# GpSimd takes the last three steps of batch 1's warped blocks, and the score maxima are turned in halves

### Which function is being tuned?

```python
x = x + attn(warp(x, shift, angle))        # warp: rigid transform of each batch's 1024 x 256 image, 4-tap bilinear
x = x + moe(reaction_diffusion(x))         # 8 experts, the best 2 per row, 256 -> 1024 -> 256

# attn: 16 heads of 16, causal
scores = where(causal, Q @ K.T / 4, -1e5)
out = softmax(scores) @ V                  # then WO, summed over heads, plus 16 * bO
```

### What does the change do?

Three things change.

- **`finish` moves to POOL.** `add_up` ends with the three operations that DVE did, waits for all eight hats, and from block 2 on waits, ahead of the last one, until DVE has read the turn of the block that used the same buffer. `FINISH_AT`, `late_summed` and `late_dve` go, and so does the wait for `late_mixed` in `gather`, since POOL itself has finished that block. DVE waits for `late_mixed` of 2 once, before it clears `z`.
- **Hats and turns are placed anew.** Blocks 4 to 7 get their hats 2 steps earlier, and the turns of blocks 2 to 7 come 1 or 2 steps earlier (block 4's from group 1 to the last step of group 0). The projections stay.
- **The maxima.** PE turns both halves of `max_parts` (two transposes of 128x32) side by side into a PSUM bank as soon as the group's last pair has been read; DVE takes the larger of the two there, writes it to PSUM, and makes the three parts from it with the sign changed on the way. `negate`, `neg_max` and `neg_rows` go. The use is counted as read only after the split. `turn_max` becomes the first use of step 8; in groups 4 and 5 it was behind two pairs.

```diff
-HATS_AT = {4: (0, 5), 5: (0, 10), 6: (1, 3), 7: (1, 8)}
-FINISH_AT = {2: (0, 2), 3: (0, 7), 4: (1, 0), 5: (1, 5), 6: (1, 10), 7: (2, 3)}
-TURN_AT = [(0, 0), (0, 1), (0, 3), (0, 8), (1, 1), (1, 6), (1, 11), (2, 4)]
+HATS_AT = {4: (0, 3), 5: (0, 8), 6: (1, 1), 7: (1, 6)}
+TURN_AT = [(0, 0), (0, 1), (0, 2), (0, 6), (0, 11), (1, 4), (1, 10), (2, 2)]
...
-                    at[TURN_STEP].append(("turn_max", 0, n + 1))
+                    at[TURN_STEP].insert(0, ("turn_max", 0, n + 1))
...
-                for d in (1, 2, 0):
-                    if d == 0 and k >= 2:
-                        pool_hold(late_mixed, k - 1)
+                for d in range(3):
...
-                g_.sem_inc(late_summed, 1)
+                pool.wait_ge(late_hats_steps, k * 8 + 8)
+                steps.do(g_.tensor_tensor(t[0], t[0], late_hats[u][1], ALU.mult))
+                steps.do(g_.tensor_tensor(t[0][:, 0], t[0][:, 0], t[0][:, 1], ALU.add))
+                if k >= 2:
+                    pool.wait_ge(max_read, USE_OF["turn_w", k - 2, 1] + 1 + 2)
+                steps.do(g_.tensor_tensor(late_warped[u], t[0][:, 0], t[0][:, 2], ALU.add))
+                g_.sem_inc(late_mixed, 1)
...
-                    pe.wait_ge(neg_ready, m + 1)
-                    ins = t_.transpose(bank[0:HG * SB, 0:P], neg_max, ident)
+                    pe.wait_ge(max_read, USE_OF["pair", LAST_PAIR, m] + 1 + 2 if m else CHUNKS + 2)
+                    for k in range(2):
+                        ins = t_.transpose(bank[0:HG * SB, k * P:(k + 1) * P], max_parts[:, k], ident)
...
-                    if i == LAST_PAIR:
-                        dve.wait_ge(max_read, use + 3)
-                        negate(m)
...
-                    v.tensor_copy(nr, bank[0:HG * SB, 0:P]).then_inc(max_read, 1)
-                    dve.wait_ge(max_read, use + 3)
-                    if not isinstance(n, int) or n:
+                    if n:
                         dve.wait_ge(neg_in, n * 48)
-                    st.do(v.tensor_copy(parts_[:, 0], nr))
-                    st.do(v.tensor_tensor(nr, nr, parts_[:, 0], ALU.subtract))
-                    st.do(v.tensor_copy(parts_[:, 1], nr))
-                    v.tensor_tensor(parts_[:, 2], nr, parts_[:, 1], ALU.subtract).then_inc(neg_parted, 1)
+                    st.do(v.reduce_max(most, both_, AX_X))
+                    st.do(v.tensor_scalar(parts_[:, 0], most, -1.0, None, ALU.mult))
+                    st.do(v.scalar_tensor_tensor(out=rest, in0=most, scalar=-1.0, in1=parts_[:, 0], op0=ALU.mult,
+                                                 op1=ALU.subtract))
+                    st.do(v.tensor_copy(parts_[:, 1], rest))
+                    v.tensor_tensor(parts_[:, 2], rest, parts_[:, 1], ALU.subtract).then_inc(neg_parted, 1)
+                    dve.wait_ge(neg_parted, n + 1)
+                    dve.sem_inc(max_read, 1)
...
-            finish(1)
+            dve.wait_ge(late_mixed, 2)
             steps.do(v.memset(z, 0.0))
```

More of the change, by code:

```diff
@@ L395, in build @@
         late_taps_in = [sem(f"late_taps_in{u}") for u in range(3)]
-        late_summed = sem("late_summed")
-        late_dve = sem("late_dve")
         late_hats_steps = sem("late_hats_steps")
@@ L419, in build @@
         max_steps = sem("max_steps")
-        neg_ready = sem("neg_ready")
         neg_parted = sem("neg_parted")
@@ L937, in steep_gather @@
                 steep_block(pool, 1, SB + k, k % 2, k // 2, late_taps[u], late_slow[u], land)
-            SUM_STEPS = 5
+            SUM_STEPS = 8
             def add_up(k):
@@ L1708, in largest @@
                 return v.reduce_max(part[:, 2 * pair:2 * pair + 2, qb], psum[:, first:first + 2, 0:keys], AX_X)
[L1710 to L1719, removed]
             def values_out(bank, b, j):
@@ L1777, in _ @@
             dve.wait_ge(xwT_done, SB + 2)
-            finish(0)
             for i, (pair, r) in enumerate(ALL_PAIRS):
@@ L1784, in _ @@
             lg, hot_1, hot_2, cand, both, pos = (rt[:, i] for i in range(6))
-            def negate(n):
-                Steps(dve, max_steps, n * 4).do(v.tensor_tensor(neg_max, max_parts[:, 0], max_parts[:, 1], ALU.max))
-                v.tensor_scalar(neg_max, neg_max, -1.0, None, ALU.mult).then_inc(neg_ready, 1)
             def side(what, i, m):
@@ L1820, in side @@
                     largest(at, pair, r).then_inc(max_read, 1)
-                    if i == LAST_PAIR:
-                        dve.wait_ge(max_read, use + 3)
-                        negate(m)
                 elif what == "turn_max":
-                    st = Steps(dve, max_steps, n * 4 + 1)
-                    nr, parts_ = neg_rows[0:HG * SB], neg_parts[0:HG * SB]
-                    v.tensor_copy(nr, bank[0:HG * SB, 0:P]).then_inc(max_read, 1)
-                    dve.wait_ge(max_read, use + 3)
-                    if not isinstance(n, int) or n:
-                        dve.wait_ge(neg_in, n * 48)
-                    st.do(v.tensor_copy(parts_[:, 0], nr))
-                    st.do(v.tensor_tensor(nr, nr, parts_[:, 0], ALU.subtract))
-                    st.do(v.tensor_copy(parts_[:, 1], nr))
-                    v.tensor_tensor(parts_[:, 2], nr, parts_[:, 1], ALU.subtract).then_inc(neg_parted, 1)
+                    st = Steps(dve, max_steps, n * 4)
+                    parts_ = neg_parts[0:HG * SB]
+                    both_ = bank[0:HG * SB, 0:2 * P].rearrange("p (k q) -> p q k", k=2)
+                    most, rest = (bank[0:HG * SB, k * P:(k + 1) * P] for k in (2, 3))
+                    if n:
+                        dve.wait_ge(neg_in, n * 48)
+                    st.do(v.reduce_max(most, both_, AX_X))
[6 more added lines that the diff above has]
+                    dve.sem_inc(max_read, 1)
                 elif what == "sum":
@@ L1960, in homes @@
                            float(S // 2 + b * S + P), ALU.add)
-            negate(0)
             side("turn_max", 0, 0)
-            finish(1)
+            dve.wait_ge(late_mixed, 2)
             steps.do(v.memset(z, 0.0))
@@ L2036, in _ @@
                 for s, uses in enumerate(at_):
-                    for k, where in FINISH_AT.items():
-                        if where == (n, s):
-                            finish(k)
                     for use in uses:
```

### What did one profiled run look like?

How to read it: one execution, slowest core, us unless ns; L and a number is a source line. 1 busy time by engine, 2 the same in 40 slices (tenths; PEclk the granted TensorE clock), 3 DMA queues, 4 the chain that set the end, 5 groups by cost and what they waited for, 6 DMA issues and landing times.

```text
span 1008.0 us, 13583 instructions
## 1 busy us (share of the span) xinstructions
PE 746.9 (74%) x4027; PEld 442.9 (44%) x4027; DVE 525.3 (52%) x1069; ACT 359.8 (36%) x912; POOL 286.6 (28%) x268
## 2 busy tenths in 40 slices
PE   0350222636868888889999897899679999999992
PEld 0340111232323333534446343577436777666772
DVE  6163555669677766576787761544513333333320
ACT  0122333361546644455474573212112222232220
POOL 0113454643865613200200024111531111122111
PEclk9965555676878889999999997999879999999996
DMA  8598888797943003999801015776479999999953
GB/s 265 190 300 298 275 301 286 251 267 247 262 151 132 33 2 126 276 291 320 300 1 44 2 40 205 255 223 193 142 237 338 303 292 303 291 294 301 290 157 94
DMA packets 136205, 216.12 MB, mean 214 GB/s; under 512 B 10357, under 2 KB 102058, under 8 KB 135978
## 3 DMA queue, kind: packets, MB, share of 16 engines
q1 hardware_dynamic: 114808, 150.78, 46.3%
q0 software_dynamic: 16784, 61.51, 19.4%
q10 hardware_dynamic: 4546, 3.08, 1.0%
HBM read 160.87 MB, written 56.37 MB: 216 GB/s over the span
## 4 chain that ended last, share of the span: by engine, by line
PE 44%; DVE 6%; DMA 4%; issue 3%; POOL 3%; SPq 1%; ACT 1%; POOLq 0%; DVEq 0%; ACTq 0%
PE psum L1482 12%; PE psum L1466 12%; PE psum L1407 4%; PE psum L1237 3%; PE psum L1473 3%; DVE arena L1708 3%; PE psum L1421 2%; POOL pairs_x L1001 2%; DMA arena<-pairs_x 2%; PE psum L1370 2%; PE psum L1250 1%; DMA arena<-qk_rows 1%; PE psum L1457 1%; PE psum L1359 1%; PE psum L1259 1%
## 5 line engine op out<-in xcount | busy, mean ns | idle before, releaser
L1160 ACT ACTIVATE arena<-psum 128x512 f32<-128x512 f32 (+3 forms) x384 | 170.6, 492 | 137.2 <-PE psum L1426 102.9
L1708 DVE TENSOR_REDUCE arena<-psum 128x2 f32<-128x1024 f32 (+2 forms) x192 | 176.1, 953 | 58.0 <-PE psum L1243 44.8
L1209 ACT ACTIVATE arena<-psum,b_cols 128x128 f32<-128x128 f32 x312 | 84.7, 383 | 271.6 <-PE psum L1473 267.2
L1466 PE MATMUL psum<-arena 128*128 128x512 f32 x312 | 148.0, 619 | 9.5 <-issue 9.5
L1482 PE MATMUL psum<-arena 128*128 128x256 f32 x624 | 146.3, 389 | 6.0 <-ACT arena L1209 6.0
L1009 POOL DMA_INDIRECT results<-arena,home x39 | 61.4, 1574 | 265.8 <-DVE arena L2033 240.5
L1237 PE MATMUL psum<-arena 96*128 96x512 bf16 (+3 forms) x384 | 110.6, 354 | 34.9 <-DVE arena L1708 17.3
L1482 PEld LDWEIGHTS psum<-arena 128*128 128x128 f32 x624 | 119.2, 196 | 23.0 <-issue 7.3
L1421 PE MATMUL psum<-arena 99*128 99x512 bf16 (+3 forms) x384 | 115.9, 340 | 10.8 <-ACT arena L1160 5.2
L2014 DVE COPY arena<-psum 128x1024 f32<-128x1024 f32 x39 | 47.7, 1224 | 109.1 <-PE psum L1466 109.1
L1466 PEld LDWEIGHTS psum<-arena 128*128 128x128 f32 x312 | 59.1, 200 | 71.3 <-issue 71.3
(11 more groups left out here) (208 smaller groups left out, 975.1 us busy)
## 6 DMA issues: line engine op xcount, KB each, us to landing
arena<-L_ffn_W SPq DMA_DIRECT2D x78, 1024.0 KB, 5.6
pairs_x<-zeros SPq DMA_DIRECT2D x4, 4160.0 KB, 25.8
arena<-qk_rows SPq DMA_DIRECT2D x16, 768.0 KB, 11.3
table<-arena SPq DMA_DIRECT2D x20, 384.0 KB, 10.0
qk_rows<-arena SPq DMA_DIRECT2D x16, 384.0 KB, 5.4
arena<-pairs_x SPq DMA_DIRECT2D x39, 130.0 KB, 4.6
qk_rows<-arena SPq DMA_DIRECT2D x16, 256.0 KB, 5.7
padded<-arena SPq DMA_DIRECT2D x2, 1328.0 KB
```

Of the source, the lines that this page charges most:

```text
L1160: nc.scalar.activation(probs[at % 2][h][:, q0:512], banks[turn % SCORE_BANKS][:, q0:512], ACT.Exp, scale=DH ** -0.5).then_inc(exp_done, 1)
L1209: ins = nc.scalar.activation(hidden_t[:, f], banks[3 + f // 4][:, (f % 4) * P:(f % 4 + 1) * P], ACT.Relu, bias=b1_cols[:, bass.ds(e, 1), f])
L1466: ins = t_.matmul(banks[half], x_t[:, c], w1_slot[u][:, c, half * 512:(half + 1) * 512], start=c == 0, stop=c == DC - 1)
L1708: return v.reduce_max(part[:, 2 * pair:2 * pair + 2, qb], psum[:, first:first + 2, 0:keys], AX_X)
```

### How long did it take before?

| what | value |
|---|---|
| median of three runs | 1002.67 us |
| profiled execution, its own time | 1009.86 us |
| its span, first to last instruction | 1008.0 us |
| busy: PE, DVE, ACT, POOL | 746.9, 525.3, 359.8, 286.6 us |
| mean granted TensorE clock | 0.875 of full speed |
| groups 0, 1, 2, 3: first exponential to the next group's | 50.4, 47.3, 58.2, 47.6 us |

### What was predicted before the run?

The prediction took the chain through batch 1's first projection, behind PE's work in groups 0 to 2, as the bound. Its terms summed to -18.7 us, set against the median 1002.67: 984.0 us, own range 976 to 990, with rivals 975.5 to 995.

### Did it help?

The edit saved 0.61% of the run time.

| | before | changed |
|---|---|---|
| median of nine runs each, one chip | 1000.88 us (998.75 to 1004.80) | 995.67 us (992.74 to 996.45) |
| profiled execution, its span | 1009.86, 1008.0 us | 996.27, 994.5 us |
| mean granted clock | 0.875 | 0.885 |
| busy: PE, DVE, ACT, POOL | 746.9, 525.3, 359.8, 286.6 us | 738.6, 510.5, 359.6, 312.4 us |

The ratio is 0.9939, interval 0.992 to 0.9958: about 6 us less, where the forecast was 18.7 less; 995.67 lies just outside its range of 975.5 to 995.

A forecast was written before the change was run, and what follows sets the result against it.

The forecast's parts named there:

- I price new waits of PE at +2.0, bounds 0 and +6: Turns of blocks 4 to 7: PE may wait for blocks that POOL finishes later, +2.0 us.
- it is DVE and its maxima, not PE, that set the pace: Steps 2 to 7 of a group: DVE busy 20 to 23 us; finish leaving group 0 priced at -1.0 us.
- -3.6 and -2.0: Group 1: steps 2 to 7 from 28.6 to about 25 us, steps 8 and 9 from 8.7 to 6.7.
- later `turn_max`, -1.0: Groups 2 to 6: PE turns maxima 0.4 us earlier each, at most 2.0, partly lost in groups 4 and 5; -1.0.
- The first exponential: Start of group 0: block 1's finish on POOL lets ACT make hats sooner, -0.8 us, between 0 and 3.3.
- the stall: Steps 8 and 9 of group 0: `negate` held beside POOL goes away, 14.7 to 6.7 us, -8.0.
- steps 3 and 4 of group 2: Without the finish and with the last turn two steps earlier, 10.2 us instead of 15.5, -5.3.
- The meetings with the addition to z: Groups 0 to 2: DVE's addition held beside POOL's longer work, +1.0 us, bounds 0 and +4.
- B: Rival: POOL sets the pace, large operations at 2.14 us, period 20.2, giving 992.4 us; chance 0.10.
- C: Rival: slower because POOL is too slow, large operations of 2.6 us, period 24, giving 1008 us; chance 0.05.
- D: Rival: nothing comes through, as group 3's start or a later load is late anyway; within 2 us; chance 0.05.
- A: Rival: DVE's maxima absorb what the finish gives back, only steps 8 and 9 gain; about -9, 994 us; chance 0.10.

The follow-up runs named there:

- Each repair alone: The change with block 4 to 7 fractions gathered earlier: 997.54 us, ratio 0.9924; the change with an own buffer for block 2's result: 994.61 us, 0.9894.
- the sum in PSUM: Sum over heads left in PSUM for the addition to z, against the kernel with both repairs: 995.69 us, ratio 0.9916.
- both repairs: The change with an own buffer for block 2's result and earlier gathers of block 4 to 7 fractions: median 992.97 us, ratio 0.9856.

### Why was the prediction wrong?

**The step that failed first** is "I price new waits of PE at +2.0, bounds 0 and +6", with the sentence ahead of it that looked only at the turns. I had worked out when POOL would ask for block 4's fractions (forecast 260, measured 259.23) and when the block would be done, but not when the fractions land against the hats, which the change had moved to step 3. In the kernel before their landing took 8.1 us as well, and nobody needed them until step 5. The wait came on ACT, and PE got it through the exponentials. Steps 2 to 7 of group 0, priced at -1.0 + 2.0, measured +6.7, +5.1 and +1.5 in three executions, 28.2 on average against 23.9 in three of before: +4.3. That the +4.3 lies inside the bounds 0 and +6 is luck: they were meant for PE at the turns, where the change shows no wait for a block. Each repair alone shows the cause: ask earlier, or don't wait for turn 0, and 23.8 comes back.

**The same stretch has a second error**, "it is DVE and its maxima, not PE, that set the pace", from which the -1.0 followed. With the finish gone and no wait for fractions these steps take 23.8 us, as before, with DVE busy 18.7 us instead of 21.0. The -1.0 came to nothing there, and one of the prediction's own signs of being wrong ("if the pairs' steps stay as long without the finish") came true in group 0. What sets their pace is open.

**The second step** is the pair of terms for group 1, -3.6 and -2.0, with "I set the difference against the median". Within the profiled pair they look more than right, -4.9 and -2.9, but by luck: the execution in which I read them was 7.2 us above the median, and the 28.6 and the 8.7 were part of that. Two others of the same kernel, 2.4 and 1.9 us above the median on their chip, had 24.4 and 6.9. Against those the change gives 24.3 on average and 5.8, so -1.2 instead of -5.6 (-1.9 without the third execution of the change, which met a long addition of its own). I had said of the held L1850 and the slow clock behind it that they "may happen again elsewhere"; they happen in one of three executions of either kernel, and so belonged to neither sum.

**The third**, small: later `turn_max`, -1.0. Groups 4 to 7 took 155.0, 155.7 and 155.0 before and 156.0, 155.8 and 155.9 after: +0.7. Group 5, where the turn now stands ahead of two pairs, takes 41.9 us instead of 41.0, group 6 40.1 instead of 40.5, the same in every execution but the one with the sum in PSUM.

Put together: -18.7, +3.3 for the fractions, +4.4 for group 1 and +1.7 for the later turns are -9.3. The first exponential, the stall and steps 3 and 4 of group 2 (below) change that by -0.5, -0.4 and +1.4, to -8.8. The three ratios make -6.1, -7.5 and -9.5 of their own medians before. The rest, up to 3 us, is within what the medians of one kernel differ by. The profiled pair differs by 13.5 us, 8 more than the medians; 6.0 of these are group 1 before.

**What was right.** The first exponential: -0.8 forecast; counted from group 0's first maximum it comes after 29.1, 29.4 and 29.4 us before and 28.0, 28.1 and 27.9 in the change, -1.3. Steps 8 and 9 of group 0: -8.0 forecast, -8.1 in the pair and -8.4 on average; the maxima's part alone gives -6.0 of it. The new split: 1.9 forecast; 0.42 and four of 0.28 measure 1.7 with gaps, and DVE's write to PSUM costs nothing extra (0.29 for L1814, 0.28 for L1813). POOL's period 18.2 and its end (345 to 349, measured 344.80). The meetings with the addition to z: +1.0 forecast; the four additions from group 0 to step 2 of group 2 take 2.3, 2.1 and 3.1 us in the change and 3.4, 1.8 and 1.6 before, +0.2 on average, and the +5 that the prediction set beside it did not come. The finish: 1.81 + 0.72 + 0.72 us where 1.80 + 0.6 + 0.6 were taken. Steps 3 and 4 of group 2: -5.3 forecast, -4.6 in the pair, -3.9 on average; the spread before (12.6 to 16.3) goes with the clock, 0.68 in the longest.

**The rivals.** B and C fall with POOL's 1.81. D falls: the first projection and the load moved by about as much, 15.4 and 16.7 us. A came nearest to the outcome, 994 against 995.67, and for steps 2 to 7 of group 0 it is right: what the finish gives back there doesn't show. It isn't the reason for the whole: with both repairs the finish on POOL is worth 3.4 us more than the maxima alone (medians of six on one chip, 992.97 against 996.41). As the change was written, the wait for the fractions ate it.

### What carries over to other kernels?

A consumer that is placed earlier must be set against each of its producers, the landing of a DMA too, and that landing is read where the transfer will run, beside the loads that are under way there. A term that is read from one execution well above the median may be part of what lifts it; read the same stretch in a second execution before it is subtracted from the median. Moving the last write of a shared buffer onto another engine can add a wait for its reader there (5.7 to 6.0 us here): a place of its own for the first such block removed it.

### What did the runs show of the hardware?

**An indirect gather can wait behind loads.** Where SP's stack loads held the hardware queue at 93% or more in the 3 us behind its issue, the gather of block 4's fractions landed after 7.8 to 10.7 us, in ten executions of five kernels; without them it took 3.8 to 4.1 (four executions). From 259 to 266 of the change's profiled execution no packet of the software queue ran at all; its first ones ran from 266 to 267, as the hardware queue's share fell from 102.7% to 41.8%. The Trainium skill ("DMA: Bandwidth & Descriptors", section "SWDGE vs HWDGE vs iDMA") says that each DMA engine takes its internal queues in turn, software and hardware ones in different queues. By that alone the gather would have had packets in those 7 us, if it was ready to send; the rows show none, and they don't show whether it was ready. So the wait beside loads is measured, and its reason is open; it wasn't tried apart.

**A long hold of the second addition goes with a longer group.** 1.36 to 1.88 us instead of 0.23 on DVE stood with 2 to 4 us more in the steps behind it, at a clock of 0.88 to 0.94 instead of 1.00. That is an association over 14 executions: the addition was freed only in a version that had not met a long one at that place. The third addition shows no such price: 1.27 and 1.42 us with both repairs, 0.23 from PSUM, and group 1 took 38.6, 39.1 and 38.9. So it isn't shown that the addition causes the longer steps.
